# One block for the expert attention, the masked cross attention and the norm between them

**Trace summary.** The page is one execution under the profiler, slowest core; times in us unless marked ns, Lnnn a source line. Parts: engine busy times, 40 slices in busy tenths (PEclk is TensorE's granted clock), DMA queues, the critical chain, the costliest instruction groups (busy, mean ns, idle before and its releaser), DMA issues. The chain is left out here.

```text
span 1275.1 us, 30130 instructions
## 1 busy us (share of the span) xinstructions
PE 1055.6 (83%) x12354; PEld 788.5 (62%) x12354; DVE 754.4 (59%) x1475; ACT 551.8 (43%) x994; POOL 448.0 (35%) x496
## 2 busy tenths in 40 slices
PE   5899999996765589999999499996989578757992
PEld 4888888874544467777777356664346446534872
DVE  2455555553865278888888458884588586601222
ACT  2455555552332156666666135552545325322120
POOL 1222222221347144444444422222244265171142
PEclk9999999999988589999999669995999688777997
DMA  7300000000000100000000000000973015111234
GB/s 232 120 1 1 1 1 1 1 1 1 1 1 1 36 2 3 3 2 3 2 3 2 1 1 2 2 3 1 330 243 92 1 36 135 35 57 38 58 96 119
DMA packets 38115, 53.23 MB, mean 42 GB/s; under 512 B 3182, under 2 KB 29428, under 8 KB 37588
## 3 DMA queue, kind: packets, MB, share of 16 engines
q1 hardware_dynamic: 35996, 47.05, 11.9%
q0 software_dynamic: 1984, 4.26, 1.0%
HBM read 29.15 MB, written 22.16 MB: 40 GB/s over the span
## 5 line engine op out<-in xcount | busy, mean ns | idle before, releaser
L495 POOL TENSOR_TENSOR c_P<-c_P,c_rl 128x1024 f32<-128x1024 f32 x32 | 60.7, 1896 | 129.7 <-DVE c_rl L624 129.7
L1372 ACT COPY e_PT<-probsT 128x512 f32<-128x512 f32 x128 | 68.8, 589 | 86.2 <-PE probsT L1309 86.2
L1439 DVE TENSOR_REDUCE e_mx<-scores 128x16 f32<-128x1024 f32 x64 | 78.4, 1225 | 33.2 <-PE scores L1297 31.8
L621 DVE TENSOR_REDUCE c_rl<-c_P 128x8 f32<-128x1024 f32 x32 | 39.0, 1220 | 81.9 <-ACT c_P L329 81.9
L1218 POOL TENSOR_TENSOR e_RK<-e_Ks,W 128x512 f32<-128x512 f32 x64 | 65.8, 1039 | 53.7 <-PE scores L1297 28.3
L521 PEld LDWEIGHTS misc<-c_xs,c_AQ 128*128 128x128 f32 x488 | 62.2, 193 | 35.0 <-issue 33.5
L1309 PE MATMUL probsT<-W,e_P 128*128 128x128 f32 x512 | 69.9, 280 | 15.4 <-ACT e_P L1379 15.4
L1442 DVE TENSOR_TENSOR e_P<-scores,e_mx 128x1024 f32<-128x1024 f32 x64 | 78.4, 1225 | 6.5
L1323 PEld LDWEIGHTS mixed<-e_Vbd,e_PT 128*64 128x64 f32 x2048 | 64.9, 138 | 26.2 <-issue 17.3
L1323 PE MATMUL mixed<-e_Vbd,e_PT 128*64 128x18 f32 x2048 | 71.3, 212 | 1.8 <-DVE e_o L1467 1.4
L545 PE MATMUL mixed<-c_PT,c_cs 128*128 128x512 f32 x128 | 68.0, 613 | 4.5 <-ACT c_RT L595 3.1
(11 more groups left out here) (354 smaller groups left out, 2480.4 us busy)
## 6 DMA issues: line engine op xcount, KB each, us to landing
hbm_dist<-u_Z SPq DMA_DIRECT2D x16, 768.0 KB, 7.7
u_S<-hbm_dist SPq DMA_DIRECT2D x64, 128.0 KB, 3.0
e_w<-in_w SPq DMA_DIRECT2D x12, 256.0 KB
W<-in_wpack SPq DMA_DIRECT2D x1, 2489.0 KB, 13.0
hbm_slots<-r_blank SPq DMA_DIRECT2D x6, 350.0 KB, 6.4
e_xin<-hbm_slots SPq DMA_DIRECT2D x6, 350.0 KB
W<-in_wpack SPq DMA_DIRECT2D x1, 2048.0 KB, 8.8
hbm_results<-r_blank SPq DMA_DIRECT2D x1, 2048.0 KB, 11.9
```

The costliest lines, as they stand in the source:

```text
L495: pool.tensor_tensor(pr, pr, bc(rl[:, a.up, :].unsqueeze(2), [P, PAIRS, KEYS]), ALU.mult).then_inc(s["scaled"], 1)
L1372: act.copy(PT[:, n % 2, half * 512:(half + 1) * 512], K.psT[:, half * 512:(half + 1) * 512]).then_inc(s["tcopied"], 1)
L1439: dve.tensor_reduce(top, sc, AX.X, ALU.max).then_inc(s["maxed"], 1)
```

**Timings so far.**

| what | value |
|---|---|
| median of 3 runs | 1272.82 us |
| the profiled execution, its own time | 1276.92 us |
| its span | 1275.1 us |
| busy PE, DVE, ACT, POOL | 1055.6, 754.4, 551.8, 448.0 us |
| expert attention, from its norm to the first score maximum | 404.42 to 449.17 us |
| its 64 units, first to last score maximum | 449.17 to 699.29 us |
| first and last score maximum of the masked cross attention | 732.75, 859.82 us |
| norm of the relative attention, first projection | 873.59, 887.27 us |

**Computes.**

```
x = x + L0_xattn(ln(x), ctx)        # cross attention, 16 heads
x = x + L0_attn(ln(x))              # linear attention and a GELU MLP
x = x + L0_ffn(ln(x))               # 4 attention experts, top 2 by a router
x = x + L1_xattn(ctx, ctx, ln(x))   # masked cross attention, 16 heads of 8
x = x + L1_attn(ln(x))              # self attention with relative positions
x = x + L1_ffn(ln(x))               # causal attention, then 8 experts, top 2
```

**Patch.** The expert attention, the masked cross attention and the norm between them become one stage, `stage_two_attentions`, with one block; the norm ahead of the experts is in it too. The relative attention's norm moves into its block, group by group. The preset of the two DRAM tensors moves to the first stage.

```diff
-        stages = [stage_cross_wide, stage_linear, stage_mlp, stage_expert_attention, stage_cross_masked,
+        stages = [stage_cross_wide, stage_linear, stage_mlp, stage_two_attentions,
# first stage, SP and POOL (POOL: slots() once, after scale of unit 12)
+                sp.wait_ge(s["filled"], 2)
+                for i in range(E1 - DENSE): sp.dma_start(K.xe[...], blank[:, :, :]).then_inc(s["preset"], 16)
+                sp.dma_start(K.ye[...], ...).then_inc(s["preset"], 16)
# ahead of the expert loop, PE
+                    biases()                # transposes of bv and product with wo, into psT
+                    turn_rows(0)
+                    turn_rows(1)
+                    route(0)
+                    queries(0)
+                    turn_rows(2)
+                    route(1)
+                    turn_rows(3)
+                    route(2)
+                    route(3)
                     keys(0)
                     values(0)
+                    masks()                 # 8 products of negm (32 columns) with the identity, into psO
+                    pe.wait_ge(q["pick"], 1)
+                    pe.wait_ge(q["negout"], 1)
                     score(0)
# the mask product of a unit
-                            pe.matmul(bank(r, cols)..., batch[rows, cols], bc(neg[rows, n, :]...), ...)
+                            pe.matmul(bank(r, cols)..., pick[rows, n % 32, :], bc(neg[rows, n // 32, b, :]...), ...)
# POOL, after the norms: pick by one copy of 128x2048; then the loop
                     for n in range(TOTAL + U):
                         t, u = divmod(n, U)
                         keys(n + 1)
+                        if n == TOTAL - 6:
+                            rows_scale(0)
+                        if n == TOTAL:
+                            wide_keys(0)
+                            pool.wait_ge(c["ones"], 1)
+                            wide_values(0)
                         if u == 1 and t >= 1:
                             weigh(t - 1)
                         if u == 2 and t >= 1:
                             biases(t - 1)
+                    for t in range(TILES):
+                        wide_keys(t + 1)
+                        wide_values(t + 1)
+                        if t % 4 == 1:
+                            rows_scale(t // 4 + 1)
# PE, end of the expert loop and the cross loop
-                    for n in range(TOTAL + U + 1):
+                    for n in range(TOTAL):
-                        score(n + 1)
+                        score(n + 1) if n + 1 < TOTAL else wide_score(0)
...
+                        if n == TOTAL - 3:
+                            pe.wait_ge(s["oTc"], TILES - 2)
+                            rows_turn((0, 1))
+                    for n in range(CTOTAL + CU + 1):
+                        t, u = divmod(n, CU)
+                        wide_score(n + 1)
+                        wide_mix(n - 1) if n else mix(TOTAL - 1)
+                        turn(TOTAL + n)
+                        if u == 0 and t + 2 < TILES:
+                            ...             # waits for ACT's copy out of the same bank
+                            rows_turn((t + 2,))
+                        if u == 1 and t <= TILES:
+                            wide_oturn(t - 1) if t else oturn(TILES - 1)
# wide_score(n): waits for shifted(TOTAL + max(n - 1, 0)) and XnT of its tile, 2 mask products,
# waits for wide_keys of its tile, 8 score products
# ACT, cross loop: rows_out(t + 2), a copy of 128x128 into XnT, between tcopy and exp of the odd units
# DVE, expert loop
+                        if u == 3 and TILES - 7 <= t < TILES - 3:
+                            wide_mask(t - (TILES - 7))      # four tiles of the cross mask each
+                        if n == TOTAL - 8:
+                            rows_stats(0)
+                        if n == TOTAL - 4:
+                            rows_norm(0)
+                            rows_norm(1)
+                    for n in range(CTOTAL + CU + 2):
+                        t, u = divmod(n, CU)
+                        wide_shift(n)
+                        normalise(TOTAL + n - 2) if n < 2 else wide_normalise(n - 2)
+                        if u == 0:
+                            rows_norm(t + 2)
+                        if u == 1 and t % G == 0:
+                            rows_stats(t // G + 1)
# stage_relative: no norm block; DVE: rows_stats of all groups, rows_norm(0), then rows_norm(g + 1)
# ahead of values(g); PE: turn_rows(g + 1) between group(g) and its distances; ACT: rows_out(g + 1);
# POOL: 1/sqrt of the groups ahead, constants() after the first, the add to X after the last rows_norm
# stage_causal: blank, its fill and the seven preset DMAs are gone; stage_moe: no wait for them
```

More of the change, by code:

```diff
@@ L496, in scale, with slots @@
                         s["scaled"], 1)
+                def slots():
+                    pool.memset(blank[:, :, :], 0.0).then_inc(s["filled"], 1)
+                    pool.wait_ge(s["filled"], 1)
+                    pool.wait_ge(K.load["rest"], 16)
+                    for i in range(E1 - DENSE):
+                        last = pool.tensor_scalar(blank[:, :, D + E1 - DENSE + i], w("token")[:, 0:CAP // P],
+                                                  float(TOPK * TILES * P + i * CAP), None, ALU.add)
+                    last.then_inc(s["filled"], 1)
                 def step(a):
@@ new lines, in wide_values @@
+                    def wide_values(t):
+                        if t >= TILES:
+                            return
+                        wait(pool, s["mixed"], TOTAL + CU * (t - 1) if t >= 2 else 0)
+                        pool.tensor_copy(V1[:, t % 2, :, :, 0:HD],
+                                         K.ctx[:, TB * t:TB * (t + 1), :].rearrange("p b (h d) -> p b h d", h=HEADS)).then_inc(
+                                             c["vin"], 1)
+                    pool.memset(Vbd[:, :, :, :, :, :, :], 0.0).then_inc(q["zeroed"], 1)
@@ new lines, in _ @@
+                    pool.wait_ge(q["zeroed"], 1)
+                    for hh in range(2):
+                        pool.memset(Vbd[64 * hh:64 * hh + 64, :, :, :, :, hh, HD].rearrange("p x e c b -> p (x e c b)"), 1.0).then_inc(
+                            q["zeroed"], 1)
+                        pool.wait_ge(q["zeroed"], hh + 2)
+                    for g in range(groups):
+                        tiles = slice(g * G, (g + 1) * G)
+                        pool.wait_ge(q["var"], g + 1)
+                        pool.tensor_scalar(rstd[:, tiles], mv[:, tiles, 1], LN_EPS, None, ALU.add).then_inc(q["vareps"], 1)
+                        pool.wait_ge(q["vareps"], g + 1)
+                        pool.tensor_tensor(rstd[:, tiles], rstd[:, tiles], K.nhalf[:, tiles], ALU.pow).then_inc(q["rstd"], 1)
@@ L1307, in turn @@
                             wait(pe, s["tcopied"], 2 * (n - 1) + half + 1)
[L1308 to L1309 removed]
+                            for i in range(4 * half, 4 * half + 4):
+                                last = pe.transpose(K.psT[:, i * P:(i + 1) * P], Pr[:, n % 2, i * P:(i + 1) * P], K.ident)
                             last.then_inc(s["turned"], 1)
@@ new lines, in rows_stats @@
+                    def rows_stats(g):
+                        if g >= groups:
+                            return
+                        dve.wait_ge(s["xsum"], (g + 1) * G)
+                        for t in range(g * G, (g + 1) * G):
+                            last = dve.bn_stats(cst[:, t, :], K.X[:, t, :])
+                        last.then_inc(m["stats"], 1)
+                        dve.wait_ge(m["stats"], g + 1)
+                        for t in range(g * G, (g + 1) * G):
+                            last = dve.bn_aggr(cmv[:, t, :], cst[:, t, :])
+                        last.then_inc(m["var"], 1)
@@ L1469, in normalise @@
                                               s["normed"], 1)
+                    dve.tensor_reduce(onehot[:, :], K.ident.rearrange("p (r i) -> p i r", r=4), AX.X, ALU.add).then_inc(
+                        q["onehot"], 1)
+                    norm_stats(dve, q["stats"], st6, mv, K.X, groups, q["var"])
+                    for g in range(groups):
+                        dve.wait_ge(q["rstd"], g + 1)
+                        for t in range(g * G, (g + 1) * G):
+                            last = dve.tensor_scalar(xn[:, t, :], K.X[:, t, :], mv[:, t, 0:1], rstd[:, t:t + 1],
+                                                     ALU.subtract, ALU.mult)
+                        last.then_inc(q["normed"], 1)
@@ L1473, in _ @@
                                       row("bo").rearrange("p (e d) -> p e d", e=E0), ALU.add).then_inc(s["biasout"], 1)
-                    queries(0)
-                    keys(0)
-                    for n in range(TOTAL + U + 2):
+                    for n in range(TOTAL):
                         t, u = divmod(n, U)
```

624 lines of the change are left out of this document (325 added, 299 removed).

**Predicted.** PE idle or waiting at three seams, and PE bounding the cross loop, were taken as the limits. Terms -14.3 + 2 - 29.2 + 16 - 4 = -29.5 us from the median 1272.82 gave 1243.3 us, range 1228 to 1256.

**Effect.** Run time went down by 3.2%.

The changed kernel takes **1233.14 us** (median of 10 runs, 1228.15 to 1234.97) against 1273.14 us (median of 10, 1268.38 to 1279.88) of the kernel before: a ratio of 0.9677, 95% interval 0.9652 to 0.9701 (given in square brackets below). That is 40.0 us less; 29.5 were forecast. The two profiled executions differ by more, 44.9 us of span (1275.1 and 1230.2), because the one of before was a long one.

What follows compares the result with a forecast made beforehand.

Steps and rivals of the forecast that it cites:

- The front: From the expert norm's statistics to the first expert maximum: the new lists, with PE as the path, save 14.3 us.
- The expert loop: In the 63 expert intervals: added mask parts mostly covered on DVE, added statistics not; 2 us lost.
- The case that the loop starts at 1.2 GHz: Rival, 15%: the clock returns as late as before, the expert loop runs 20 us at the lower level; 1255 us.
- The seam: From last expert to first cross maximum: 4.3 us instead of 33.5, saving 29.2 us.
- the stall behind it: In the third cross unit PE waits for POOL's second-tile keys, queued behind the last weighing and biases; 5.1 us lost.
- The cross loop: The 31 cross intervals: 143 us instead of 127.1 through stall, lower clock and extra work; 16 us lost.
- The clock: In the cross loop: PE's clock falls in the stall, full level 28.7 us after resuming; 10 us lost.
- The case of a quick return: Rival, 22%: in the cross loop the clock holds or comes back at once; 9 us less, 1234 us.
- Statistics: In the cross loop: three groups fall in odd units without a DVE gap, about 0.9 each reaching PE; 2.7 us lost.
- The last expert tile's work: Its transposes and output product, formerly drain, come into the cross loop; 1.8 us lost.
- Relative attention: First projection 6.1 us earlier, less 2.1 us of later transposes on PE, partly hidden by DMA; 4 us saved.
- The presets: Moved to the first stage, covered by POOL's free time, their DMA meeting nothing there: 0, bounds -2 and +2.

Runs made afterwards that it cites:

- front_alone: The kernel before with only the expert stage's new front; cross attention keeps its own block and norm, relative attention and presets as before: 1255.78 us, ratio 0.9853.
- front_filled: best1 plus transposes that nothing reads on PE: 26 at the MLP stage's end, 6 behind the expert biases, 8 behind the mask rows: 1216.46 us, ratio 0.9561.
- stall_filled: The changed kernel plus 36 transposes that nothing reads on PE, ahead of the waiting score products of the third cross unit: 1227.84 us, ratio 0.9641.
- relative_back: The changed kernel with relative attention and its norm as in the kernel before: 1238.89 us, ratio 0.9720.
- presets_back: The changed kernel with the presets of the two DRAM tensors back at the end of the causal stage: 1232.64 us, ratio 0.9651.
- presets_alone: The kernel before with only the presets moved from the causal stage to the first stage: 1275.15 us, ratio 0.9998.
- keys_early: The changed kernel with POOL's keys and values of the second cross tile moved ahead of the last expert tile's weighing: 1222.11 us, ratio 0.9590.
- best1: keys_early with the expert norm's statistics group by group and relative attention's first norm after two groups of statistics: 1218.06 us, ratio 0.9562.
- best1_again: best1 unchanged, run and profiled a second time: 1219.02 us, ratio 0.9584.

**Why the prediction came out as it did.**

**The front: -17.0 instead of -14.3.** The mechanism held: the first turned rows start 6.3 us behind the statistics (6.5 forecast), and PE is the path. Two terms were too large. Transposes, router and queries end some 12.4 us later and not 14.0: the router matmuls of one group take 1.71 us where I had added 1.87 four times, and the rest of it overlaps. The mask products take 1.10 us and not 2.2: sixteen small ones, which I had priced as transposes of 128 columns. front_alone shows the same 27.78 us by itself. The clock's return during the router, which I had put into the upper bound of 17 us, came for 3.4 us in three kernels with the same front and was worth 2.3 to 2.6 us there.

**The expert loop: +1.5 instead of +2.** The right size for the wrong reason. 1.3 of it is one interval at the start (4.75 instead of 3.42), which shrinks to 3.42 in front_filled, where the clock was back by then; the masks, the statistics and the scalings, which I had charged for, cost nothing that can be seen. The case that the loop starts at 1.2 GHz (15%) did come, in a short form: a mean of 0.84 from 440 to 450 puts the return at 443.2, some 8 us into the loop, and it cost these 1.3 us and not 12.

**The seam: -29.1 instead of -29.2**, and the stall behind it as computed: POOL's `weigh(15)` at 711.3 by the old clock is 698.55 by the new, and the trace has 698.48; PE's idle 5.45 us stand against 5.1.

**The cross loop: +6.9 instead of +16.** This is the step that failed, by its sizes. The loop's second interval is 10.98 us (10.14 forecast), but the 29 behind it came 9.7 us cheaper:
- *The clock, 10 forecast.* By stall_filled it is 4.9, at most 6.6. The fall came in the stall, as said. The extra of a unit was about right (7.67 us against 5.07 in the fourth interval, 2.6 as forecast); the length was wrong: the upper level was back 16.0 us after PE had resumed (16.3 in relative_back and presets_back), and not 28.7. I had taken the length from the one return that I had read the earlier trace rows, and by presets_alone and front_alone (22.3 and 16.0) it was the longest of three at that seam. (The five intervals there cost 7.8 us beyond 3.84 each, 5.4 on average, and not 8.1 and 5.5.) What sets the length stays open: PE was busy for 15.24 of the 16 us here, but behind the old seam, where the pipeline was only filling, the return came as soon in one trace. The case of a quick return (22%) gave 1234, and the measured 1233.14 meets that number by luck: the clock did not come back at once, and another 4.8 us were saved by the small terms that follow.
- *One transpose per tile, 2.8 forecast: 0.* The steady intervals alternate between 3.89 and 3.83, before between 3.95 and 3.78; both pairs average 3.86.
- *Statistics, 2.7 forecast: 0.4.* Around a group the intervals are 4.93, 3.07, 4.00 and 3.62, 0.18 over four usual ones. DVE is late once and PE catches up in the next interval. Of the three groups one fell into the stall.
- *The last expert tile's work, 1.8 forecast: 2.1*, from the four intervals 4.67, 4.21, 4.69 and 3.98 of keys_early; a group of statistics and two meetings with POOL's keys (below) are in it.

On the engine ports the forecast added nothing, against the rule by which 14 scalings could have cost DVE 27 us. All fourteen per-tile scalings of the loop stand at 0.34 us each in the trace: none met a key build. Elsewhere the collision is real, as two rows of the changed kernel and one of keys_early show:

```profile
716.65 1.90 POOL L1228 TENSOR_TENSOR x_RK<-ctxT,W 128x1024 f32<-128x1024 f32 x1
717.26 1.44 DVE L1695 TENSOR_TENSOR X<-X,e_ya 128x128 f32<-128x128 f32 x1
702.19 1.48 DVE L1650 TENSOR_SCALAR x_xn<-X,x_mv,x_rstd 128x128 f32<-128x128 f32 x1
```

The third is a per-tile scaling that met a key build (701.69, 1.89 us): 1.48 us instead of 0.34, so moving the keys can bring such a meeting about.

The addition, 0.29 us at 697.61, ends 0.15 us behind POOL's pass; in the front four scalings take 2.76 us instead of 1.12 beside the `pick` copy at 416.31, and best1's 1.97 is a further case. By the Trainium skill (SBUF — State Buffer, "SBUF: two separate sides") VectorE and GpSimd share one pair of ports as an exclusive lock that is held for a whole instruction. The trace agrees with that. What decides is whether the two meet, and the forecast was right here because POOL's keys happened to lie elsewhere in the tile.

On the clock the trace speaks twice against waiting for a quick return: at 703.76 PE resumed and stayed busy, and the upper level came 16.0 us later; and behind the old seam it came after 28.7, 22.3 and 16.0 us in three kernels with the same code there. The Trainium skill (TensorE: Matmul & The Clock Gate, "What's actually happening") has activity release a clock that is halved by default. That agrees with the fall in the stall, and with keys_early and stall_filled, in which activity kept the clock or most of it. The 16.0 us of dense work at the lower level are not the short stretch that a gate opened by activity would give, and best1_again's fall behind a gap of 0.81 us does not follow from it.

**Relative attention: -5.0 instead of -4.** -6.0 to the first projection (-6.1 forecast), and the transposes that now lie between projections cost 1.0 instead of 2.1 (the traces spread: 120.6 to 122.9 us from the projection to the next norm, 119.4 to 120.2 in the old order). relative_back: 5.7 in the time.

**The presets: 0 forecast, 0 measured** by presets_back and presets_alone. Of the -5.0 in the last stretch 4.4 lie between its two norms (73.7 instead of 78.1 us). presets_back, with the transfers where they were, has 74.7 there, so at most 1.1 us of that gain can be the move's, less than the kernels with the presets in front differ among themselves; what the rest comes from stays open. With the +2.7 ahead of the expert stage, which is the clock's, they make 2.3 us that the sum didn't have.

The misses in the traces add up: 2.7 (front), 0.5 (expert loop), 9.1 (cross loop), 1.0 (relative attention) and 2.3 (outside), less 0.3 of small ones, are 15.3 us, the 44.9 of the traces less the 29.5 forecast. Of these, 4.9 are only the profiled executions' distance from the medians.

**What to carry to other kernels.**

When two stages are merged, write down the list of every engine across the seam, the idle stretches too: POOL had 8.9 us with nothing to do right ahead of the 5.45 us that PE waited for it, and moving two calls was worth 11 us, more than a quarter of what the whole merge had brought. Price a stall together with the clock, but read the clock's part from several traces and carry it as a range, since it differed by 6 us between two traces of the same seam. Small work added to an engine with slack in the next unit was nearly free here even where the unit at hand has no gap: look at the sum over a few units, not at the one interval that grows. And before a difference of 2 or 3 us in one stretch is put down to an edit, look at the same stretch in the kernels that lack the edit: here that undid the filling's gain in the front and the presets' gain in the causal stage.

**What the runs showed of the hardware.**

- A PE gap of 5.45 us was followed by 16.0 to 16.3 us at 1.2 GHz in three kernels, with PE nearly always busy in it (15.24 of 16 us in the changed kernel). A gap of 1.53 us behind the filling was still followed by a low stretch of 3.4 us, and in best1_again such a stretch came behind no gap above 0.81 us.
- Behind one seam with the same code the upper level came back 28.7, 22.3 and 16.0 us after PE had resumed, and the loop behind it took 127.1, 124.2 and 121.2 us.
- 36 transposes of 128x128 whose result nobody reads take 4.09 us, 0.11 each; put into the stall, they cut its low stretch from 17 to 3.4 us, and the trace by 4.9. At the last norm 38 of them cut one of 20.5 to 3.4 us, worth 2 to 4 us.
- Small matmuls pay the lower clock nearly in full: sixteen router matmuls of 4 columns took 3.41 us at 1.2 GHz and 1.89 with the clock back, sixteen of 8 columns 3.42 and 2.09.
- The same drain, in the same kernel run twice, took 22.2 and 19.4 us by whether the clock fell in it, and the same front 26.85 and 24.87: a difference of 3 us between two profiled executions says nothing of a change.
- A VectorE addition of 0.29 us that met a GpSimd pass took 1.44 us and ended 0.15 us behind that pass; a scaling of 0.34 us took 1.48.
